# GpSimd makes layer 0's low weight halves, ahead of its scatter, through four staging slots

## The chip, the cores and the metric

The kernel runs on one core of a Trainium2 chip. The metric is device time in microseconds for one execution. Engines: PE is TensorE, DVE is VectorE, ACT is ScalarE, POOL is GpSimd, SP is SyncE, which here only issues DMAs. Before the change three runs took 720.42, 716.83 and 720.07 us, median 720.07.

## The reference, cut to what matters

Two layers, each `x = x + attention(norm(x)) * silu(ffn(norm(x)))`, on x of 16 batches of 512 rows of 128 (8192 rows). The feed-forward part sends every row to one of eight experts.

```python
xn = _layernorm(x, axis=-1)
s = _L0_attn_ref(xn, Wq, Wk, Wv)            # softmax attention, 512 x 512 scores per batch
g = _silu(_L0_ffn_ref(xn, gate_w, gate_b, w1, b1, w2, b2))
x = x + s * g
...
logits = flat_x @ gate_w + gate_b
_, topk_idx = jax.lax.top_k(logits, TOP_K)   # TOP_K = 2
e_star = jnp.max(topk_idx, axis=-1)          # the one expert of each row
for i in range(NUM_EXPERTS):                 # 8 experts, w1[i] 128 x 512, w2[i] 512 x 128
    h = jax.nn.gelu(flat_x @ w1[i] + b1[i], approximate=False)
    y = h @ w2[i] + b2[i]
    out = jnp.where((e_star == i)[:, None], y, out)
```

Layer 1 has the same shape with a linear attention (softplus features, 16 heads), a relu and a softmax gate.

## The kernel before, in words

**Precision.** PE multiplies f16 operands. Each f32 operand is held as a high half (its f16 rounding) and a low half (f32 value less high half, in f16), and a product is three matmuls: high by high, high by low, low by high (`product`, the lines 1153, 1154 and 1155 of the profile). So each expert weight needs a high and a low half: w1_16 and w2_16, for eight experts, 16 pieces of 128x512.

**How the weights of layer 0 are made.** POOL issues 16 casting DMAs (lines 396 and 397), which read f32 weights from memory and land as f16, the high halves. SP loads the same weights once more as f32 (line 272), piece by piece, into two slots of 128x512, `w_in`; these slots lie in the memory of `h16`, which the experts use later. DVE subtracts the high half from the f32 piece (line 707, `weights_low`) and counts `w_lo` up. SP reloads a slot when `w_lo` says that it is free. DVE does this twice in each attention batch from batch 6 to batch 13, so 16 times. PE waits for all 16 before its first expert tile.

**The stages of layer 0, in order.** First the norm: DVE takes statistics, ACT scales, DVE makes high and low halves of the rows (lines 776 and 778), PE transposes and computes the router's logits. Then DVE chooses each row's expert for the first half of the rows in twelve short chained operations (lines 828 to 845), and only then adds the bias to the logits of the last units (line 799), which frees the PSUM bank that PE needs for them; after that attention starts. Attention runs over 16 batches of four row blocks. For each block PE computes scores, transposes the exponentials (line 1242) and multiplies by the values; DVE takes the row maximum (line 953), a reciprocal (973) and the low half of the transposed block (975); ACT does the exponential and copies. The second half of the expert choice and the routing run on DVE between blocks of batches 0 to 5 and end in `pos` (line 915), the place of each row in the sorted order.

**The scatter.** When `pos` is there, POOL writes the rows to memory in sorted order by 64 indirect DMAs (line 410), beside attention. SP then waits for all of them and starts to load expert tiles (transposing DMAs of line 316, row numbers of line 318) into a ring of six.

**The experts.** 39 tiles of 256 rows: PE multiplies by w1, ACT applies gelu (line 621), DVE and ACT split the result in halves, PE multiplies by w2, DVE adds the bias (line 1087), and POOL scatters the result by two indirect DMAs a tile (line 421).

**Zero fill.** SP also fills the two buffers of sorted rows (one for each layer, 5 MB each) with padding rows, line 277, from a piece of SBUF. Both fills are issued early; the one for layer 1 stands behind the first two weight pieces.

Each engine runs its own instructions in the order of the program; what orders the engines among each other are semaphores.

Of the kernel before, what the change touches and what calls it, by code (L numbers as in the profile page):

```python
# [6 lines left out]
ALU = mybir.AluOpType  # L7
# [8 lines left out]
def past(engine, sem, value):  # L16

    if not (isinstance(value, int) and value <= 0):
        engine.wait_ge(sem, value)
# [18 lines left out]
def build(nc, x_d, wq_d, wk_d, wv_d, gate_w, gate_b, ew1, eb1, ew2, eb2, wqkv_d, router_w, router_b,  # L38
          fw1, fb1, fw2, fb2, out_d):
    NB, TB, D = x_d.shape  # L40
    E, _, FF = ew1.shape
    NH = 16
    DH = D // NH
    K = TB // P
# [26 lines left out]
    with ExitStack() as ctx:  # L71
# [3 lines left out]
        def sem(name):  # L75
# [8 lines left out]
        w1_16 = sb("w1_16", [P, E, 2, FF], F16)  # L84
        w2_16 = sb("w2_16", [P, E, 2, C, D], F16)
# [102 lines left out]

        NORM_STEPS = 5
        BESIDE = 3  # L190
        assert 2 * BESIDE + E == NB - 2

        NAMES = ["w_in0", "w_in1", "w_hi", "w_lo",
                 "stats", "norm_step", "r0", "newton", "rstd", "xn", "hi", "lo", "xt", "xts", "logits", "lg", "onehot", "routed", "rank",
# [1 line left out]
                 "up", "h", "h_hi", "h_hi_v", "h_lo", "down", "y_v"  # L196
                 ] + [f"{n}{r}" for n in ("ld", "st") for r in range(RING)]

        ONLY = [["t_mm", "t_hi", "t_lo", "v_mm", "v_hi", "v_lo", "score", "rmax", "expd", "rcp", "pt", "pt_hi",
                 "pt_lo", "pv", "att"],  # L200
                ["silu", "times_att", "added", "under_top", "gate_e"]]
        L = [{n: sem(f"{n}_{l}") for n in NAMES + ONLY[l]} for l in range(2)]
# [60 lines left out]
        @block.sync  # L263
        def _(sp_):
            def load_piece(l, n, slot):

                w1, w2 = ((ew1, ew2), (fw1, fw2))[l]
                if n % 2:
                    dst, src = w_in[:, slot, :].rearrange("p (c d) -> p c d", c=C), w2[n // 2].rearrange("(c p) d -> p c d", p=P)
                else:  # L270
                    dst, src = w_in[:, slot, :], w1[n // 2]
                sp_.dma_start(dst, src).then_inc(L[l][f"w_in{slot}"], 16)

            def fill_rows(l):

                n = PADS[l] * ROW // 2
                sp_.dma_start(rows_d[l].bitcast(I32).rearrange("(p a r) d -> p a (r d)", p=P, a=1).rearrange(
                    "p a (c n) -> p (a c) n", n=n),
                    pad_rows[:, 0:PADS[l], :].rearrange("p (o r) n -> p o (r n)", o=1).to_broadcast(
                        [P, PER // PADS[l], n])).then_inc(s_zeroed[l], 16)  # L280

            def load_b2(l):
                sp_.dma_start(b2[:, :, :].rearrange("p e d -> p (e d)"),
                              (eb2, fb2)[l].rearrange("(o e) d -> o (e d)", o=1).to_broadcast([P, E * D])).then_inc(s_b2, 16)

            sp_.dma_start(unit(x_sb, 0), unit_rows(x_d, 0)).then_inc(s_x[0], 16)
            for i, w in enumerate((wq_d, wk_d, wv_d)):
                sp_.dma_start(wsmall[:, i, :], w).then_inc(s_small, 16)
            sp_.dma_start(wsmall[:, 3:6, :], wqkv_d.rearrange("(g o) d -> o g d", g=3)).then_inc(s_small, 16)
            for l, (w, b) in enumerate(((gate_w, gate_b), (router_w, router_b))):  # L290
                sp_.dma_start(rw32[:, l, :], w).then_inc(s_small, 16)
                sp_.dma_start(rbias[:, l, :], b.rearrange("(o e) -> o e", o=1).to_broadcast([P, E])).then_inc(s_small, 16)
            for l, b in enumerate((eb1, fb1)):
                sp_.dma_start(b1_rows[l * E * C:(l + 1) * E * C, :], b.rearrange("e (c p) -> (e c) p", p=P)).then_inc(
                    s_small, 16)
            for u in range(1, NU):
                sp_.dma_start(unit(x_sb, u), unit_rows(x_d, u)).then_inc(s_x[u], 16)
            sp_.wait_ge(s_const, 2)
            fill_rows(0)
            load_b2(0)  # L300
            def load_pieces(l):
                for n in range(2 * E):

                    past(sp_, L[l]["w_lo"], n - 1)
                    load_piece(l, n, n % 2)
                    if l == 0 and n == 1:
                        fill_rows(1)
            load_pieces(0)

            def experts(l):  # L310
                def step(s):

                    j, r = s // RING, s % RING
                    src = rows_d[l][s * TS:s * TS + TS]
                    past(sp_, L[l]["up"], 2 * (s - RING + 1))
                    sp_.dma_start_transpose(xgt[:, r, :, :], src[:, 0:2 * D]).then_inc(L[l][f"ld{r}"], 16)
                    past(sp_, L[l][f"st{r}"], 32 * j)
                    sp_.dma_start(ids[:, r, :].unsqueeze(2),
                                  src[:, 2 * D:ROW].bitcast(U32).rearrange("(t p) n -> p t n", p=P),
                                  allow_slow_non_contiguous=True).then_inc(L[l][f"ld{r}"], 16)  # L320
                for i in range(4):
                    sp_.wait_ge(L[l][f"scat{i}"], 16 * NT // 4)
                for s in range(MT):
                    step(s)

                for r in range(RING):
                    sp_.wait_ge(L[l][f"st{r}"], 32 * len(range(r, MT, RING)))

            def load_y(l, u, slot, loaded):

                src = y_d[l][bass.ds(u * KU * P, KU * P)] if not isinstance(u, int) else \
                    y_d[l][u * KU * P:(u + 1) * KU * P]
                sp_.dma_start(slot, src.rearrange("(k p) d -> p k d", p=P)).then_inc(loaded, 16)  # L333

            experts(0)
            for u in range(NU):
                load_y(0, u, y_all[u], y_in(0, u)[0])
            load_b2(1)
            load_pieces(1)
            experts(1)  # L340

            def store(h):
                u, i = h // 2, h % 2
                sp_.wait_ge(FIN["added"], h + 1)
                sp_.dma_start(out_d[h].rearrange("(k p) d -> p k d", p=P),
                              unit(x_sb, u)[:, K * i:K * i + K]).then_inc(s_out[i], 16)

            for u in range(NU):
                load_y(1, u, y_all[u], y_in(1, u)[0])
            for h in range(NB):  # L350
                store(h)
            for i in range(2):
                sp_.wait_ge(s_out[i], 16 * NU)
# [3 lines left out]
        def _(pool):  # L357
            g = nc.gpsimd
# [34 lines left out]
            def weights_high(l, w1, w2):  # L393

                for e in range(E):
                    g.dma_start(w1_16[:, e, 0, :], w1[e]).then_inc(L[l]["w_hi"], 16)
                    g.dma_start(w2_16[:, e, 0, :, :], w2[e].rearrange("(c p) d -> p c d", p=P)).then_inc(
                        L[l]["w_hi"], 16)

            def scatter(l):  # L400

                pool.wait_ge(L[l]["routed"], 3)
                pool.wait_ge(s_zeroed[l], 16)
                pool.wait_ge(s_const, 18)
                pool.wait_ge(L[l]["hi"], NU)
                pool.wait_ge(L[l]["lo"], NU)

                for t in range(NT):
                    past(pool, L[l][f"scat{t % 4}"], 16 * (t // 4))
                    g.indirect_dma_start(rows_d[l][:, :], bass.IndirectOffsetOnAxis(pos[:, t:t + 1], 0),  # L410
                                         xn16[:, t, :], None).then_inc(L[l][f"scat{t % 4}"], 16)
# [13 lines left out]
            for u in range(NU):  # L425
                pool.wait_ge(s_x[u], 16)
            weights_high(0, ew1, ew2)
            scatter(0)
            experts(0)
            pool.wait_ge(L[1]["added"], NU)  # L430
# [241 lines left out]
        def _(dve):  # L672
# [265 lines left out]
            def attention():  # L938
# [25 lines left out]
                def body(b, j, p):  # L964
                    for q in range(K):
                        u = K * b + q
                        if within(u + 2, NT):
                            row_max(u + 2, (q + 2) % K)
                        if q == 0 and within(b + 1, NB):
                            t_low(b + 1, 1 - p)  # L970
                        dve.wait_ge(S["expd"], u + 1)
                        past(dve, S["att"], u - 3)
                        v.reciprocal(rden[:, q:q + 1], rsum[:, q:q + 1]).then_inc(S["rcp"], 1)
                        dve.wait_ge(S["pt_hi"], u + 1)
                        v.tensor_tensor(pt16[:, q % 2, 1, :, :],  # L975
                                        bank[:, 4 + q % 2, :].rearrange("p (k n) -> p k n", k=K),
                                        pt16[:, q % 2, 0, :, :], ALU.subtract).then_inc(S["pt_lo"], 1)
                        if q == 2 and within(b + 1, NB):
                            v_low(b + 1, 1 - p)
                        if q % 2 and (not isinstance(b, int) or 2 * BESIDE <= b < 2 * BESIDE + E):  # L980
                            weights_low(0, b - 2 * BESIDE, q // 2, q // 2, b - 2 * BESIDE + 1)
                        if isinstance(u, int) and u in beside:
                            beside[u]()
                        if isinstance(b, int) and b == 2 * BESIDE - 1 and q == K - 1:
                            dve.wait_ge(L[0]["w_hi"], 16 * 2 * E)
                in_pairs(dve, NB, body, peeled=BESIDE)

            def linear_attention():
# [425 lines left out]
```

## Time and profile before

| what | value |
|---|---|
| three runs | 720.42, 716.83, 720.07 us, median 720.07 |
| profiled execution | 716.48 us, span 714.7 us |
| PE busy | 497.6 us (70%) |
| DVE busy | 530.0 us (74%) |
| ACT busy | 511.8 us (72%) |
| POOL busy | 327.2 us (46%) |
| mean granted clock of TensorE | 0.899 |
| DMA | 69.08 MB |

The profiled execution's own time is 1.8 us more than its span, and 3.6 us under the median of the three runs. The span is the time from the first to the last instruction; all times of the trace count from its start. No engine is busy the whole time, so the time is set by a chain that passes from engine to engine, and what an operation is worth depends on which engine is waited for where it stands.

### The profile page before, as it was taken

To read this page: it belongs to the slowest core of one execution; us is meant where nothing else is said; L and a number is where in the kernel's file an instruction comes from. 1 tells how busy PE (TensorE), PEld (TensorE's weight loads), DVE (VectorE), ACT (ScalarE), POOL (GpSimd) and SP (SyncE) were. 2 spreads that over 40 slices of the span, in tenths; PEclk is the share of its full clock that TensorE was granted. 3 is DMA by queue.
4 is the path that set the end of the run, shared out by engine and by line. 5 is a ranking of instruction groups with operands and counts; after the bars stand their busy time and mean duration, and the time that the engine had idled before them with its cause. 6 is when DMAs were issued, how large, how long until landed. Compare 5 with 4: busy or idle time off the path is not lost.

```text
span 714.7 us, 18067 instructions
## 1 busy us (share of the span) xinstructions
PE 497.6 (70%) x5427; PEld 408.3 (57%) x5428; DVE 530.0 (74%) x1216; ACT 511.8 (72%) x1145; POOL 327.2 (46%) x338
## 2 busy tenths in 40 slices
PE   1247889999997989899201364777777989989700
PEld 0135666777776878798201351545445878879600
DVE  3866979999984767577259858799998776767648
ACT  3995777888886767577358864699997766767535
POOL 2600000777761767576400320777750466667710
PEclk9999999999998999999755565799999999999955
DMA  8997000233313334333370270222223243433289
GB/s 223 341 279 174 1 1 1 65 116 108 107 49 62 86 74 85 69 81 75 96 202 0 30 91 15 81 83 92 92 66 60 48 77 77 82 74 85 48 207 262
DMA packets 134521, 69.08 MB, mean 97 GB/s; under 512 B 79194, under 2 KB 126368, under 8 KB 134464
## 3 DMA queue, kind: packets, MB, share of 16 engines
q1 hardware_dynamic: 114624, 47.28, 27.2%
q0 software_dynamic: 19840, 21.07, 12.5%
q8 instruction: 32, 0.52, 0.3%
q14 instruction: 25, 0.20, 0.1%
HBM read 30.93 MB, written 33.18 MB: 90 GB/s over the span
## 4 chain that ended last, share of the span: by engine, by line
DVE 26%; PE 17%; POOL 17%; issue 16%; ACT 11%; DMA 7%; SPq 2%; DVEq 2%; POOLq 0%; ACTq 0%
POOL sorted_rows L410 9%; POOL experts_y L421 7%; PE bank L1153 6%; PE bank L1154 5%; PE bank L1155 5%; DMA experts_y<-prob,ids 4%; ACT tv L465 3%; DVE ss L996 3%; ACT slots L474 3%; DMA w<-experts_y 2%; DVE stats L729 2%; SPq L333 1%; DVE w L1120 1%; DVE x_sb L1127 1%; DVE pt L975 1%
## 5 line engine op out<-in xcount | busy, mean ns | idle before, releaser
L421 POOL DMA_INDIRECT experts_y<-prob,ids x156 | 167.7, 1075 | 120.2 <-DVE prob L1087 76.3
L410 POOL DMA_INDIRECT sorted_rows<-xn,pos x128 | 133.6, 1044 | 160.6 <-DVE pos L915 122.2
L621 ACT ACTIVATE pt<-bank,b 128x256 f32<-128x256 f32 x312 | 122.7, 474 | 70.7 <-PE bank L1155 52.4
L1153 PE MATMUL bank<-w,h 128*128 x624 | 120.5, 221 | 4.8 <-DVE h L1081 4.7
L1154 PE MATMUL bank<-w,h 128*128 x624 | 118.1, 221 | 0.0
L1155 PE MATMUL bank<-w,h 128*128 x624 | 118.1, 221 | 0.0
L1153 PE MATMUL bank<-xgt,w 128*128 128x256 f16 x312 | 86.5, 277 | 17.5 <-issue 7.0
L1155 PE MATMUL bank<-xgt,w 128*128 128x256 f16 x312 | 86.7, 278 | 0.0
L1154 PE MATMUL bank<-xgt,w 128*128 128x256 f16 x312 | 86.7, 278 | 0.0
L1153 PEld LDWEIGHTS bank<-w,h 128*128 128x128 f16 x624 | 61.5, 99 | 14.0 <-issue 11.9
L1077 DVE CAST h<-pt 128x512 f16<-128x512 f32 x78 | 35.1, 450 | 41.9 <-ACT pt L621 41.1
L1178 PE MATMUL bank<-ident,xn 128*128 128x128 f16 x256 | 28.4, 310 | 53.8 <-DVE xn L778 53.8
L1081 DVE TENSOR_TENSOR h<-pt,h 128x512 f16<-128x512 f32 x78 | 54.0, 692 | 15.7 <-ACT h L628 13.7
L1154 PEld LDWEIGHTS bank<-w,h 128*128 128x128 f16 x624 | 61.3, 98 | 5.1 <-issue 0.3
L1155 PEld LDWEIGHTS bank<-w,h 128*128 128x128 f16 x624 | 61.4, 98 | 0.0
L1178 PEld LDWEIGHTS bank<-ident,xn 128*128 128x128 f16 x256 | 26.4, 147 | 54.5 <-DVE xn L778 54.5
L1079 DVE TENSOR_TENSOR h<-pt,h 128x512 f16<-128x512 f32 x78 | 54.6, 700 | 2.7
L628 ACT ACTIVATE h<-pt 128x512 f16<-128x512 f32 x78 | 49.2, 630 | 4.2
L1087 DVE TENSOR_TENSOR prob<-bank,b 128x256 f32<-128x256 f32 x78 | 32.8, 421 | 24.4 <-DMA experts_y<-prob,ids 23.9
L1153 PE MATMUL bank<-tv,pt 128*128 128x128 f16 x256 | 46.4, 220 | 6.1 <-DVE pt L975 5.4
L975 DVE TENSOR_TENSOR pt<-bank,pt 128x512 f16<-128x512 f32 x64 | 43.7, 682 | 7.6 <-ACT pt L544 6.7
L953 DVE TENSOR_REDUCE nmax<-bank 128x1 f32<-128x512 f32 x64 | 44.0, 687 | 6.1 <-PE bank L1155 4.8
(197 smaller groups left out, 1456.1 us busy)
## 6 DMA issues: line engine op xcount, KB each, us to landing
sorted_rows<-slots SPq DMA_DIRECT2D x2, 5031.0 KB, 31.4
w<-experts_y SPq DMA_DIRECT2D x16, 512.0 KB, 7.2
x_sb<-in_L_attn_x SPq DMA_DIRECT2D x8, 512.0 KB, 7.0
h<-in_L_ffn_w SPq DMA_DIRECT2D x16, 256.0 KB
h<-in_L_ffn_W SPq DMA_DIRECT2D x16, 256.0 KB, 2.8
out<-x_sb SPq DMA_DIRECT2D x16, 256.0 KB, 3.4
experts_y<-prob,ids POOLq DMA_INDIRECT x156, 2.5
w<-in_L_ffn_w POOLq DMA_DIRECT2D x16, 128.0 KB, 24.1
```

Of the source, the lines that this page charges most:

```text
L410: g.indirect_dma_start(rows_d[l][:, :], bass.IndirectOffsetOnAxis(pos[:, t:t + 1], 0), xn16[:, t, :], None).then_inc(L[l][f"scat{t % 4}"], 16)
L421: g.indirect_dma_start(y_d[l][:, :], bass.IndirectOffsetOnAxis(ids[:, r, t:t + 1], 0), y_sb[:, s % 2, t, :], None, bounds_check=NT * P - 1 ...
L621: a.activation(h32[:, g, c * TS:c * TS + TS], bank[:, 2 + 2 * (r % 2) + g, c * TS:c * TS + TS], ACT.Gelu if l == 0 else ACT.Relu, bias=b1[ ...
L628: a.activation(h16[:, r % 2, 0, 2:4, :].rearrange("p c n -> p (c n)"), h32[:, 1, :], ACT.Copy).then_inc(S["h_hi"], 1)
L953: v.tensor_reduce(nmax[:, q:q + 1], bank[:, q, :], AX.X, ALU.max, negate=True).then_inc(S["rmax"], 1)
L975: v.tensor_tensor(pt16[:, q % 2, 1, :, :], bank[:, 4 + q % 2, :].rearrange("p (k n) -> p k n", k=K), pt16[:, q % 2, 0, :, :], ALU.subtract ...
L1079: v.tensor_tensor(lo[:, 0, :], h32[:, 0, :], hi[:, 0, :], ALU.subtract).then_inc(S["h_lo"], 1)
L1081: v.tensor_tensor(lo[:, 1, :], h32[:, 1, :], hi[:, 1, :], ALU.subtract).then_inc(S["h_lo"], 1)
L1153: pe.matmul(out, left(0), right(0), start=start, stop=False)
L1154: pe.matmul(out, left(0), right(1), start=False, stop=False)
L1155: return pe.matmul(out, left(1), right(0), start=False, stop=stop)
L1178: m = pe.transpose(dst[:, h, k, :], hl[:, i * K + k, h, :], ident16[:])
```

## The change

The 16 subtractions of layer 0 leave DVE's attention loop. POOL does them with `tensor_tensor`, after its casting DMAs have all landed and before its scatter. The f32 pieces get four slots instead of two, which is all of `h16`. SP's fill of layer 1's buffer now stands behind all 16 pieces, not behind the second. SP also waits for the last step of the routing before it loads tiles, since those overwrite the routing's scratch memory. Layer 1's subtractions stay on DVE, with two slots.

```diff
-        ONLY = [["t_mm", ...
+        ONLY = [["w_in2", "w_in3", "t_mm", ...
...
             def load_pieces(l):
+                slots_of_pieces = (4, 2)[l]
                 for n in range(2 * E):
 
-                    past(sp_, L[l]["w_lo"], n - 1)
-                    load_piece(l, n, n % 2)
-                    if l == 0 and n == 1:
-                        fill_rows(1)
+                    past(sp_, L[l]["w_lo"], n - slots_of_pieces + 1)
+                    load_piece(l, n, n % slots_of_pieces)
             load_pieces(0)
+            fill_rows(1)
...
+                sp_.wait_ge(L[l]["routed"], 4)
                 for i in range(4):
                     sp_.wait_ge(L[l][f"scat{i}"], 16 * NT // 4)
...
+            def weights_low(l):
+
+                pool.wait_ge(L[l]["w_hi"], 16 * 2 * E)
+                for n in range(2 * E):
+                    e = n // 2
+                    t = (w1_16, w2_16[:].rearrange("p e h c d -> p e h (c d)"))[n % 2][:, e, :, :]
+                    pool.wait_ge(L[l][f"w_in{n % 4}"], 16 * (n // 4 + 1))
+                    g.tensor_tensor(t[:, 1, :], w_in[:, n % 4, :], t[:, 0, :], ALU.subtract).then_inc(L[l]["w_lo"], 1)
...
             weights_high(0, ew1, ew2)
+            weights_low(0)
             scatter(0)
...
-                        if q % 2 and (not isinstance(b, int) or 2 * BESIDE <= b < 2 * BESIDE + E):
-                            weights_low(0, b - 2 * BESIDE, q // 2, q // 2, b - 2 * BESIDE + 1)
                         if isinstance(u, int) and u in beside:
                             beside[u]()
-                        if isinstance(b, int) and b == 2 * BESIDE - 1 and q == K - 1:
-                            dve.wait_ge(L[0]["w_hi"], 16 * 2 * E)
```

On POOL, in layer 0, before (w_16 are the halves, the two L39x rows the last casting DMAs):

```order
L396 DMA w_16<-in_L_ffn_w 128x512
L397 DMA w_16<-in_L_ffn_w 128x4x128
L410 DMA sorted_rows<-xn,pos 9984x258 x64
L421 DMA experts_y<-prob,ids 8192x128 x78
L396 DMA w_16<-in_L_ffn_W 128x512
```

And now (h is the memory in which the f32 pieces lie):

```order
L396 DMA w_16<-in_L_ffn_w 128x512
L397 DMA w_16<-in_L_ffn_w 128x4x128
L407 TENSOR_TENSOR w_16<-h,w_16 128x512 x16
L419 DMA sorted_rows<-xn,pos 9984x258 x64
L430 DMA experts_y<-prob,ids 8192x128 x78
```

Sixteen subtractions stand between the last casting DMA and the first row of the scatter.

On DVE, inside the attention loop, four row blocks of one batch before (pt is the low half of a block, tv the low halves of t and of the values, nmax the row maximum):

```order
L975 TENSOR_TENSOR pt<-bank,pt 128x512
L706 ISA
L707 ISA
L707 REGISTER_ALU
L707 TENSOR_TENSOR w_16<-h,w_16 128x512
L951 REGISTER_ALU
L953 TENSOR_REDUCE nmax<-bank 128x1
L973 RECIPROCAL rden<-rsum 128x1
L975 TENSOR_TENSOR pt<-bank,pt 128x512
L947 TENSOR_TENSOR tv<-bank,tv 128x512
```

And now:

```order
L985 TENSOR_TENSOR pt<-bank,pt 128x512
L961 REGISTER_ALU
L963 TENSOR_REDUCE nmax<-bank 128x1
L983 RECIPROCAL rden<-rsum 128x1
L985 TENSOR_TENSOR pt<-bank,pt 128x512
L957 TENSOR_TENSOR tv<-bank,tv 128x512
```

The subtraction and its register work are gone from between two row blocks; nothing else changes its place.

On SP, behind the fill of layer 0's buffer (the first row; b is the second bias), before:

```order
L277 DMA sorted_rows<-slots 1664x1x774
L283 DMA b<-in_L_ffn_b 128x1024
L272 DMA h<-in_L_ffn_w 128x512
L272 DMA h<-in_L_ffn_w 128x4x128
L277 DMA sorted_rows<-slots 3328x1x387
```

And now the end of the weight pieces, 16 of which stand ahead of layer 1's fill:

```order
L271 DMA h<-in_L_ffn_w 128x512
L271 DMA h<-in_L_ffn_w 128x4x128
L276 DMA sorted_rows<-slots 3328x1x387
L315 DMA_TRANSPOSE xgt<-sorted_rows 128x2x256
L317 DMA ids<-sorted_rows 128x2x1
```

The fill (5 MB) now waits until POOL has done its thirteenth subtraction.

## Rows read from the trace of the kernel before

**Rows 1.** The page's chain that ended last: shares of the span by line.
```profile
POOL sorted_rows L410 9%; POOL experts_y L421 7%; PE bank L1153 6%; PE bank L1154 5%; PE bank L1155 5%; DMA experts_y<-prob,ids 4%; ACT tv L465 3%; DVE ss L996 3%; ACT slots L474 3%; DMA w<-experts_y 2%; DVE stats L729 2%; SPq L333 1%; DVE w L1120 1%; DVE x_sb L1127 1%; DVE pt L975 1%
```

**Rows 2.** The scatter, the window 124.9 to 213: xcount, busy us, mean ns.
```profile
L410 POOL DMA_INDIRECT sorted_rows<-xn,pos x64 | 68.6, 1072 | 111.5 <-DVE pos L915 92.3 <-issue 19.2
```

**Rows 3.** Timeline of DVE and POOL: start us, length us, engine, line.
```profile
136.31 0.68 DVE L707 TENSOR_TENSOR w<-h,w 128x512 f32 x1
136.46 1.38 POOL L410 DMA_INDIRECT sorted_rows<-xn,pos  x1 [0.30 <-issue]
138.14 0.97 POOL L410 DMA_INDIRECT sorted_rows<-xn,pos  x1 [0.30 <-issue]
...
211.74 0.97 POOL L410 DMA_INDIRECT sorted_rows<-xn,pos  x1 [0.31 <-issue]
```

**Rows 4.** PE's timeline: the transposes of three row blocks in a row.
```profile
191.82 0.60 PE L1242 MATMUL bank<-ident,prob 128*128 128x128 f32 x4
193.58 0.60 PE L1242 MATMUL bank<-ident,prob 128*128 128x128 f32 x4
195.44 0.60 PE L1242 MATMUL bank<-ident,prob 128*128 128x128 f32 x4
```

**Rows 5.** PE's timeline at the handover: last attention product, first two expert tiles.
```profile
214.86 0.22 PE L1153 MATMUL bank<-tv,pt 128*128 128x128 f16 x1 [0.61 <-ACT slots L525]
...
217.64 0.28 PE L1153 MATMUL bank<-xgt,w 128*128 128x256 f16 x1 [1.95 <-DMA ids<-sorted_rows]
...
221.40 0.39 PE L1153 MATMUL bank<-xgt,w 128*128 128x256 f16 x1 [1.63 <-DMA ids<-sorted_rows]
```

**Rows 6.** ACT's timeline there: first gelu of the first and second tile.
```profile
218.68 0.84 ACT L621 ACTIVATE pt<-bank,b 128x256 f32<-128x256 f32 x2 [1.23 <-PE bank L1155]
...
223.00 0.84 ACT L621 ACTIVATE pt<-bank,b 128x256 f32<-128x256 f32 x2 [1.59 <-PE bank L1155]
```

**Rows 7.** Casting DMAs and zero fills, issue to landing; DMA by window.
```profile
L397 POOL DMA_DIRECT2D w<-in_L_ffn_w x8: 767/798/922, 22.6 to 31.7; - x8
...
DMA to landing us min/median/max: 3.2/10.3/35.3
...
DMA to landing us min/median/max: 22.2/31.4/40.6
...
45.00:55.00 10.00, 3.71 (x70) 3.63 (x71) 5.51 (x16) 9.91 (x16) 0.00 (x0) 1.00 1.21 283
```

**Rows 8.** Groups of DVE's instructions, window 53 to 64.2, and a wait in 57:72.
```profile
L778 DVE TENSOR_TENSOR xn<-tv,xn 128x1024 f16<-128x1024 f32 x2 | 2.5, 1226 | 0.1
...
L776 DVE CAST xn<-tv 128x1024 f16<-128x1024 f32 x2 | 1.4, 690 | 0.0
L830 DVE TENSOR_TENSOR xgt<-xgt,from_last 128x256 f32<-128x256 f32 x2 | 0.9, 426 | 0.1
...
L828 DVE TENSOR_REDUCE best<-lg 128x32 f32<-128x256 f32 x2 | 0.8, 415 | 0.0
...
PE bank L1153 <- DVE lg L799: 1.6, 1, 1.6
```

**Rows 9.** POOL's timeline near the start: elementwise operations on 16 and 128 columns.
```profile
5.13 0.20 POOL L388 TENSOR_SCALAR_AFFINE_SELECT headcol<-headcol 128x16 f32<-128x16 f32 x1
5.28 0.29 POOL L390 CAST ident<-ident 128x128 f16<-128x128 f32 x1
```

**Rows 10.** DVE and POOL in the experts: start us, length us.
```profile
236.28 0.54 DVE L1077 CAST h<-pt 128x512 f16<-128x512 f32 x1 [0.23 <-ACT pt L621]
236.85 0.75 DVE L1079 TENSOR_TENSOR h<-pt,h 128x512 f16<-128x512 f32 x1
...
236.88 0.98 POOL L421 DMA_INDIRECT experts_y<-prob,ids  x1 [0.31 <-issue]
...
239.30 0.43 DVE L1077 CAST h<-pt 128x512 f16<-128x512 f32 x1 [0.21 <-ACT pt L621]
239.76 0.69 DVE L1079 TENSOR_TENSOR h<-pt,h 128x512 f16<-128x512 f32 x1
```

More of the change, by code:

```diff
@@ L190, in build @@
         BESIDE = 3
-        assert 2 * BESIDE + E == NB - 2
         NAMES = ["w_in0", "w_in1", "w_hi", "w_lo",
@@ L197, in build @@
                  ] + [f"{n}{r}" for n in ("ld", "st") for r in range(RING)]
-        ONLY = [["t_mm", "t_hi", "t_lo", "v_mm", "v_hi", "v_lo", "score", "rmax", "expd", "rcp", "pt", "pt_hi",
+        ONLY = [["w_in2", "w_in3", "t_mm", "t_hi", "t_lo", "v_mm", "v_hi", "v_lo", "score", "rmax", "expd", "rcp", "pt", "pt_hi",
                  "pt_lo", "pv", "att"],
```

## The prediction

> **What bounds the kernel now.** I read the page's chain first: the costliest line on it is POOL's scatter of layer 0 and 1, with 9% of the span [rows 1]. So in layer 0, where the scatter runs beside attention, two things end at nearly the same moment: attention on PE, and the scatter, whose rows the experts need. Then I read the timelines of POOL, PE and ACT around the handover, and last DVE's groups and the DMA windows between 45 and 65 us, where the new work will stand.
>
> The scatter: 64 indirect DMAs, the first at 124.9 us right behind `pos`, the last at 211.74, mean 1072 ns, with 0.30 us before each [rows 2, 3]. An undisturbed one takes 0.97 + 0.30 = 1.27 us. One that begins while a subtraction of line 707 runs on DVE takes 1.38 and more: the one at 136.46 began 0.15 us into a subtraction of 0.68 us [rows 3]. 63 steps at 1.27 are 80.2 us; they took 86.8. The surplus of 6.6 us is 0.41 for each of the 16 subtractions of the loop, the same amount by which the row shown is longer. POOL waits while DVE subtracts.
>
> Attention: the transposes of three row blocks start at 191.82, 193.58 and 195.44 [rows 4]. The step of 1.86 us has a subtraction of DVE in it, the one of 1.76 us has not. They differ by 0.10 us although DVE does 0.68 us more work in one of them, so DVE is not the pace; PE is, which has no wait in either row.
>
> The handover: PE starts its last attention product at 214.86, is done 1.95 us before 217.64, thus at 215.69, and waits for tile 1 until 217.64. Ready at 219.77, it waits 1.63 us more for tile 2 [rows 5]. ACT would be ready for the first gelu at 217.45 and for that of tile 2 at 221.41, and starts at 218.68 and 223.00 [rows 6].
>
> **What the change takes away.** (1) The scatter loses 6.6 us: its last row starts at 205.1, and tiles load while attention still runs. (2) Attention: 8 batches at 0.10 us is 0.8 us. The 10.9 us that leave DVE (16 x 0.68 [rows 3]) give no more, by the same rows [rows 4]; between 0 and 2 us are possible, I take 0.8. (3) The handover: PE is free at 214.9 and finds its tiles there. ACT is free at 217.45 - 0.8 = 216.65, and the first half tile needs 218.68 - 217.64 = 1.04 us of PE, so is there at 215.9: gelu 1 starts at 216.65, 2.0 earlier. ACT needs 221.41 - 218.68 = 2.73 us for a tile, so gelu 2 starts at 219.4, where PE's product is long there (214.9 + 2.13 + 1.60 = 218.6). That is 223.00 - 219.4 = 3.6 us earlier, the 0.8 included. From there the experts run as before. Least: 0.8, if another wait takes the place of the loads. Most: 5, if ACT's and PE's next tiles also close up. I take 3.6.
>
> **What the change adds.** (4) POOL's subtractions wait for all casting DMAs. These landed up to 35.3 us after issue, so at 31.7 + 35.3 = 67.0; the slower zero fill took 40.6 [rows 7]. Both share saturated DMA engines (283 GB/s in 45 to 55 us [rows 7]). The 5 MB fill of layer 1 goes behind the pieces, 17.8 us at that rate; two more 0.26 MB pieces come in, 1.9 us. So the castings are done at 67.0 - 17.8 + 1.9 = 51 us. The fill itself now runs in a stretch without DMA work long before the scatter and costs nothing; only layer 1 needs it.
>
> (5) One subtraction on POOL is not in the trace. Its nearest rows: 0.20 us for 16 columns, 0.29 for 128 [rows 9], 0.8 ns a column, so 0.60 for 512 with one input. With two inputs read one after the other the column part doubles, 1.0 us. I take 0.8. Sixteen need 13 to 16 us, from 51 to 64 or 67. They are far from holding up the scatter at 124.9 us: that slack is over 55 us.
> The Trainium skill has a price for it: GPSIMD Engine Reference, § 3.1, measured 4497 ns for a two-input add of 2048 f32 columns, so an estimated 1.1 us for 512. The trace has no row that tests it. With it the sum below would be 3.6 more.
>
> (6) What lies beside them. From 53.1 to 64.2 us DVE runs back to back: two casts, two low halves, then the twelve operations of the expert choice, of which four are reductions of 0.42 us and eight have two inputs in SBUF [rows 8]. There is no slack behind it: PE waits 1.6 us for the logits' bias that stands at its end [rows 8], and attention starts with that. Whatever DVE loses here, all of layer 0 loses, `pos` and scatter too.
> Does DVE lose? POOL waits for DVE's two-input operations (above). In the other direction, an indirect DMA of POOL, which reads only its 128 row numbers, begins at 236.88, and the cast and subtraction of DVE beside it take 0.54 and 0.75 us; three microseconds later, alone, 0.43 and 0.69 [rows 10]. So DVE pays too, a little, for a little reading. A POOL subtraction reads 1024 elements a partition. If the two engines take turns, each of DVE's 4 + 8 operations waits for one POOL subtraction: 12 x 0.8 = 9.6, less the four reductions during which POOL gets on by itself, 4 x 0.41 = 1.6. That is 8.0 us. Bounds: 0, if DVE never waits for long; 12 x 1.0 = 12 us at most. I take 8.0.
> The Trainium skill, SBUF — State Buffer, § Who interferes with whom, says that a DVE instruction with two SBUF inputs and a GpSimd instruction that reads SBUF share a port, and that the second to issue fully blocks until the first is done. The trace agrees for POOL behind DVE, at 0.41 us in each of 16 cases. By this rule the change is a loss, by the sum without it a gain.
>
> **The sum.** -3.6 + 8.0 = +4.4 us. The profiled execution of 716.48 us (span 714.7 and 1.8 around it) would become 720.9. It was 3.6 below the median of the three runs, so the median goes from 720.07 to 724.5.
>
> **The rivals.** A measurement of this kernel tells about 0.5%, 3.6 us, from no change.
>
> R1, no turns: DVE's operations go first, or POOL releases what they share between pieces, and the choice ends at 64.2 as now. For it: DVE's lengthening by 0.06 to 0.11 us is all that the trace shows [rows 10]. Against it: POOL's 0.41 us for DVE's work is a full wait [rows 3]. Then the time is 720.07 - 3.6 = 716.5, down to 715 with the most of (3).
>
> R2, late castings: they do not speed up by the whole 17.8 us, as their own element count and not the bytes limits them, and land after 60 us. Then only the last operations of the choice meet a POOL subtraction, four or five at 0.8 us, and later attention's, which read PSUM, meet none. For it: the castings of layer 0 were issued by 32 us and the least landed in 3.2, the last in 35.3 [rows 7]. Against: they shared the engines with a fill that is gone. About +3.5 - 3.6, so 720.
>
> R3, the change doesn't do what it says: DVE's low halves of attention (line 975) and POOL's rows collide as well, and the scatter keeps its 1.38 us a row. Then nothing of (1) and (3) comes and (6) stays: 720.07 + 8.0 - 0.8 = 727.3. Against it: rows beside line 975 take 0.97 us.
>
> The forecast decides against R1 from 0.3 us a collision on: 12 x 0.3 = 3.6 eats the gain.
>
> **How the numbers follow.** Forecast 724.5: 0.40. R1: 0.34. R2: 0.19. R3: 0.07. Slower by over 0.5% (above 723.7) is most of the forecast, which is spread from 721 to 728, 0.36, and most of R3, 0.06: 0.42. Faster by over 0.5% (below 716.5) is two thirds of R1, since it has 716.5 at its dear end and 715 at its cheap one: 0.24. The rest is within: 0.34. The range reaches from R1 with its best handover, 714.5, to the forecast with 12 us of collisions, 720.07 - 3.6 + 12 = 728.5. The forecast's own range is 721 to 728.5.
>
> **What would show each step.** (1) The scatter's 64 rows all near 0.97 us, 80 us from first to last. (2) PE's steps 1.76 us in all of batches 6 to 13. (3) No wait of PE for row numbers at the first two tiles. (4) POOL's first subtraction near 51 us; near 60 or later is R2. (5) The spacing of POOL's subtractions where DVE is idle. (6) The window from DVE's last scaling to line 799: 11.1 us now, 19 by the forecast, 11 by R1; and the first exponential of attention and `pos` shifted by the same amount. The prediction is wrong if DVE's two-input operations keep their 0.42 and 1.23 us and their spacing while POOL subtracts.

## The result: slower by 1.6%

The changed kernel takes 729.8 us (median of 4 runs, 728.59 to 733.56) against 719.79 us before (4 runs, 716.83 to 720.42). The ratio is 1.0156, 95% interval 1.0108 to 1.0204, so the loss is 8 to 15 us. The profiled execution took 730.64 us, its span is 728.9; it was one of the slower of its kernel, that of before the fastest of its own, so their difference of 14.2 us is more than the change is worth.

The page's chain that ended last, shares of the span by line, after the change:

```profile
PE bank L1159 10%; PE bank L1160 10%; PE bank L1161 9%; DMA experts_y<-prob,ids 4%; POOL experts_y L430 3%; ACT tv L475 3%; PE bank L1248 3%; ACT slots L484 2%; DVE ss L1002 2%; ACT pt L631 2%; DMA w<-experts_y 2%; DVE stats L739 2%; DVE h L1087 1%; SPq L333 1%; DVE w L1126 1%
```

The scatter, which headed this list before with 9% [rows 1], is gone from it. So the change did what it says there. POOL's timeline shows both ends of the new work (start us, length us; x is how many instructions a line merges):

```profile
52.57 7.83 POOL L407 TENSOR_TENSOR w<-h,w 128x512 f16<-128x512 f32 x7 [20.10 <-DMA w<-in_L_ffn_w]
60.94 13.75 POOL L407 TENSOR_TENSOR w<-h,w 128x512 f16<-128x512 f32 x9 [0.53 <-DMA h<-in_L_ffn_w]
137.22 1.05 POOL L419 DMA_INDIRECT sorted_rows<-xn,pos  x1 [62.54 <-DVE pos L925]
...
217.53 0.97 POOL L419 DMA_INDIRECT sorted_rows<-xn,pos  x1 [0.30 <-issue]
236.60 1.13 POOL L430 DMA_INDIRECT experts_y<-prob,ids  x1 [18.10 <-DVE prob L1093]
```

The subtractions begin at 52.6 us and end at 74.7: the first seven 1.12 us apart, the last nine, beside DVE's two-input operations, 1.53. The scatter now takes 217.53 - 137.22 = 80.3 us from its first row to its last, 86.8 before [rows 3], but it begins 12.3 us later. DVE's timeline in the stretch that decides:

```profile
52.89 7.85 DVE L777 TENSOR_SCALAR tv<-x_sb,nw_y,shift 128x128 f32<-128x128 f32 x8
60.78 0.69 DVE L786 CAST xn<-tv 128x1024 f16<-128x1024 f32 x1
61.50 2.06 DVE L788 TENSOR_TENSOR xn<-tv,xn 128x1024 f16<-128x1024 f32 x1
63.48 1.64 DVE L786 CAST xn<-tv 128x1024 f16<-128x1024 f32 x1
65.16 2.06 DVE L788 TENSOR_TENSOR xn<-tv,xn 128x1024 f16<-128x1024 f32 x1
67.13 0.41 DVE L838 TENSOR_REDUCE best<-lg 128x32 f32<-128x256 f32 x1
67.58 0.93 DVE L839 TENSOR_TENSOR xgt<-lg,best 128x256 f32<-128x256 f32 x1
68.54 1.26 DVE L840 TENSOR_TENSOR xgt<-xgt,from_last 128x256 f32<-128x256 f32 x1
69.83 0.42 DVE L841 TENSOR_REDUCE expert<-xgt 128x32 f32<-128x256 f32 x1
...
76.02 0.35 DVE L809 TENSOR_TENSOR lg<-bank,rbias 128x64 f32<-128x64 f32 x2
```

The same two ends before the change (the rows between them are [rows 8]):

```profile
53.07 2.13 DVE L767 TENSOR_SCALAR tv<-x_sb,nw_y,shift 128x128 f32<-128x128 f32 x8
...
64.10 0.35 DVE L799 TENSOR_TENSOR lg<-bank,rbias 128x64 f32<-128x64 f32 x2
```

The low halves went from 1.23 to 2.06 us, an operation of the choice from 0.42 to 1.26, the reductions kept their 0.42. The eight scalings in the first row (x times the norm's scale plus its shift, 128 rows at a time), 2.13 us before, take 7.85. The first of the two casts kept its 0.69 us: it began while POOL waited for a weight piece. The second, beside a subtraction, took 1.64. The last row is 11.9 us late, and what hangs on it with it: `pos` 12.3, PE's last attention product 227.17 instead of 214.86, 12.3.

### The profile page after: what moved, and what is told of

Its sections match the earlier page's. It is cut to its first block, busy times and chain, and to the rows that moved or that the text cites. A ratio compares the mean times of both kernels' runs of the same rounds, so it can differ in the third digit from the quotient of the medians.

```text
span 728.9 us, 18040 instructions
## 1 busy us (share of the span) xinstructions
PE 502.4 (69%) x5427; PEld 412.6 (57%) x5428; DVE 534.5 (73%) x1200; ACT 512.3 (70%) x1145; POOL 338.6 (46%) x354
## 4 chain that ended last, share of the span: by engine, by line
PE 33%; DVE 27%; ACT 14%; issue 12%; DMA 6%; POOL 3%; SPq 2%; DVEq 1%; ACTq 0%; POOLq 0%
PE bank L1159 10%; PE bank L1160 10%; PE bank L1161 9%; DMA experts_y<-prob,ids 4%; POOL experts_y L430 3%; ACT tv L475 3%; PE bank L1248 3%; ACT slots L484 2%; DVE ss L1002 2%; ACT pt L631 2%; DMA w<-experts_y 2%; DVE stats L739 2%; DVE h L1087 1%; SPq L333 1%; DVE w L1126 1%
## 5 line engine op out<-in xcount | busy, mean ns | idle before, releaser
L430 POOL DMA_INDIRECT experts_y<-prob,ids x156 | 165.5, 1061 | 132.3 <-DVE prob L1093 86.7
L419 POOL DMA_INDIRECT sorted_rows<-xn,pos x128 | 125.5, 981 | 130.8 <-DVE pos L925 92.4
L1159 PE MATMUL bank<-xgt,w 128*128 128x256 f16 x312 | 86.8, 278 | 14.5 <-issue 10.8
```

The source lines that it names most:

```text
L430: g.indirect_dma_start(y_d[l][:, :], bass.IndirectOffsetOnAxis(ids[:, r, t:t + 1], 0), y_sb[:, s % 2, t, :], None, bounds_check=NT * P - 1 ...
L1159: pe.matmul(out, left(0), right(0), start=start, stop=False)
```

## The experiments

Experiments 4, 5 and 6 have a single execution each, so their argument goes by the trace and not by the time.

**1. Wait for the first choice.** POOL subtracts only when VectorE has chosen the experts of the first half of the rows.

```diff
                 pool.wait_ge(L[l]["w_hi"], 16 * 2 * E)
+                pool.wait_ge(L[l]["onehot"], 1)
```

> The changed kernel, but GpSimd's subtractions also wait until VectorE has finished the choice of the experts for the first half of the rows. Theory A (VectorE and GpSimd take turns, and only the stretch from 53 to 64 us matters): the choice ends at 64.1 us as before the change, attention starts on time, the subtractions run from about 64 to 83 us and meet at most six operations with two SBUF inputs of the second choice, under 3 us. The gain at the handover stays: 716 to 720 us. Rival B (the loss is the later zero fill and the order of the DMAs): the fill stays late here, so the time stays near 730 us. Rival C (a subtraction on GpSimd costs wherever it runs beside VectorE): the wait moves with it, 12 us are lost between 64 and 90 us, near 730 us.

Measured: 719.29 us (10 runs) against 719.45 (25 runs), ratio 0.9998, interval 0.9967 to 1.0030. The whole loss is gone, with the late fill still in place: B falls, and C with it, since the 12 us did not come back between 64 and 90 us. DVE's and POOL's timelines:

```profile
52.88 2.13 DVE L778 TENSOR_SCALAR tv<-x_sb,nw_y,shift 128x128 f32<-128x128 f32 x8
...
64.13 5.60 POOL L408 TENSOR_TENSOR w<-h,w 128x512 f16<-128x512 f32 x5 [31.69 <-DVE onehot L856]
...
77.12 1.36 DVE L840 TENSOR_TENSOR xgt<-lg,best 128x256 f32<-128x256 f32 x1
78.51 1.26 DVE L841 TENSOR_TENSOR xgt<-xgt,from_last 128x256 f32<-128x256 f32 x1
...
87.07 0.42 DVE L840 TENSOR_TENSOR xgt<-lg,best 128x256 f32<-128x256 f32 x1
```

The scalings are back at 2.13 us. The subtractions last until 83.2, and four operations of the second choice meet them and take up to 1.36 us; at 87 us, with POOL quiet, the same line takes 0.42. `pos` came 4.0 us later than before the change, and that is what ate the gain. The four operations account for 2.8 us of it, as A allowed. Another 1.3 us stand ahead of them: from the bias addition at the end of the first choice to the start of the second passed 12.8 us instead of 11.45. There PE's products took longer, as experiment 3 shows.

**2. The fill back in its old place.**

```diff
                     load_piece(l, n, n % slots_of_pieces)
+                    if l == 0 and n == 1:
+                        fill_rows(1)
             load_pieces(0)
-            fill_rows(1)
```

> The changed kernel with the zero fill of layer 1's buffer back behind the second weight piece. Theory A: the casting DMAs land at 67 to 70 us again, so GpSimd subtracts from there to 88 us, past the stretch from 53 to 64 us; the choice ends at 64.1 us, and the time is as in the run before this one, 716 to 720 us. Then it was the earlier landing of the weights, which the moved fill brought, that put the subtractions beside the critical stretch. Rival C: near 730 us.

Measured: 720.62 us against 719.45, ratio 1.0027, interval 0.9992 to 1.0062.

```profile
69.51 18.58 POOL L408 TENSOR_TENSOR w<-h,w 128x512 f16<-128x512 f32 x16 [36.38 <-DMA w<-in_L_ffn_w]
```

The castings landed at 69.5 us, the stretch from 53 to 64 us stayed clear, and the second choice was hit instead: `pos` is 4.8 us late, 3.5 of it in that choice. The one line that moved the fill brought the castings 17 us forward, and with them the subtractions right onto DVE's chain. Without it the change would have cost nothing to be told from zero.

**3. No low halves at all.** Zeros for layer 0's low halves, no f32 loads.

```diff
+            for e in range(E):
+                g.memset(w1_16[:, e, 1, :], 0.0).then_inc(L[0]["w_lo"], 1)
+                g.memset(w2_16[:, e, 1, :, :], 0.0).then_inc(L[0]["w_lo"], 1)
...
             weights_high(0, ew1, ew2)
-            weights_low(0)
...
-            load_pieces(0)
             fill_rows(1)
```

> The low halves of layer 0's weights are left out (zeros, set by GpSimd in its idle time near 6 us), and so are the f32 loads that they need. Nobody subtracts. This bounds what taking the 16 subtractions off VectorE can give. Theory A: attention keeps its 8.45 us a batch, the scatter's last row starts at 205.1 us, the first result row of the experts goes out 3.4 us earlier than before the change, at 224.3. If that comes through to the end, 716.4 us; if the experts' stage gives it back (the first result came 8.9 us late in the changed kernel and the last 12.0), 719.5 us.

Measured: 716.05 us against 719.45, ratio 0.9956, interval 0.9927 to 0.9986. So much were the subtractions worth on DVE: 3.2 us of the time (1.0 to 5.3 by the interval), of 10.9 us of work. The first result leaves DVE at 223.91, 2.5 us earlier than before the change, the last of layer 0 2.0 us earlier. Expected were 3.4; 0.9 is missing, since `pos` itself came 0.9 later. The windows from the end of the first choice to the start of the second show where, before the change and in this run (five busy times and counts, PE's first; then the granted clock, the DMA share and GB/s):

```profile
64.10:75.50 11.40, 9.16 (x86) 5.43 (x86) 5.43 (x13) 5.27 (x12) 0.00 (x0) 1.00 0.13 23
64.00:76.50 12.50, 10.30 (x86) 5.67 (x86) 5.43 (x14) 4.68 (x11) 0.00 (x0) 0.60 0.07 8
```

PE needs 1.1 us more for the same 86 products, with a granted clock of 0.60 for 1.00, so for most of the stretch at its lower level, 1.2 GHz. DVE is as busy as before, and POOL does nothing. In all eleven traces the stretch is as much longer as PE's busy time in it; the clock is at 0.59 to 0.64 in six of the seven in which PE was busy for over 9.5 us, and 1.00 in the seventh, experiment 4; in the other four it is 1.00 or, once, 0.71. Why it fell stays open. In the changed kernel this is the 0.4 us by which `pos` is later than the choice.

**4. Wait for the rows' low halves.** As 1, with `pool.wait_ge(L[l]["lo"], NU)`: the subtractions begin with the choice.

> The changed kernel, but GpSimd's subtractions wait until VectorE has made the low halves of all rows (59.0 us), so they begin with the choice of the experts. Theory A: the eight scalings and the casts keep 2.1 and 0.7 us; of the choice all eight two-input operations collide. In the changed kernel one that follows another such operation took 0.83 us longer, one that follows a reduction 0.4: 4 x 0.83 + 4 x 0.4 = 4.9 us, so the choice ends at 69 us and the span is 4.9 - 3.4 = 1.5 us more than before the change, up to 4.6 if the experts give the gain back. Rival D (only the scalings lose): the choice ends at 64.1 us.

Measured in one run: 724.69 us, span 723.0, beside a median of before of 719.45. DVE's timeline:

```profile
52.81 2.13 DVE L778 TENSOR_SCALAR tv<-x_sb,nw_y,shift 128x128 f32<-128x128 f32 x8
...
60.39 1.26 DVE L841 TENSOR_TENSOR xgt<-xgt,from_last 128x256 f32<-128x256 f32 x1
61.69 0.42 DVE L842 TENSOR_REDUCE expert<-xgt 128x32 f32<-128x256 f32 x1
62.14 0.81 DVE L846 TENSOR_TENSOR xgt<-from_last,expert 128x256 f32<-128x256 f32 x1
62.98 1.26 DVE L847 SCALAR_TENSOR_TENSOR lg<-xgt,lg 128x256 f32<-128x256 f32 x1
...
67.92 1.31 DVE L856 TENSOR_TENSOR onehot<-expert,from_last 128x256 f16<-128x256 f32 x1
```

All eight two-input operations are longer, the choice ends at 69.2 us, 5.1 after its old end; A said 4.9. The scalings, casts and low halves are as before the change. D falls. `pos` is 5.8 us late.

**5. Halves of a subtraction.** Each of POOL's operations in two of 256 columns, at the changed kernel's place.

```diff
-                    g.tensor_tensor(t[:, 1, :], w_in[:, n % 4, :], t[:, 0, :], ALU.subtract).then_inc(L[l]["w_lo"], 1)
+                    g.tensor_tensor(t[:, 1, 0:FF // 2], w_in[:, n % 4, 0:FF // 2], t[:, 0, 0:FF // 2], ALU.subtract)
+                    g.tensor_tensor(t[:, 1, FF // 2:FF], w_in[:, n % 4, FF // 2:FF], t[:, 0, FF // 2:FF],
+                                    ALU.subtract).then_inc(L[l]["w_lo"], 1)
```

> The changed kernel with each subtraction on GpSimd split in two of 256 columns, 32 in all, at the same place. Theory A (turns: one operation of VectorE waits for one of GpSimd): a scaling waits for about 0.6 us instead of 1.1, so the eight scalings take about 4.5 us instead of 7.85, and each operation of the choice waits 0.3 to 0.4 instead of 0.8, but now all eight are met: in all 6 to 8 us between 53 us and the end of the choice instead of 12, 725 us. Rival E (the two share a bandwidth, so what counts is the sum of elements): the loss stays at 12 us, 730 us.

Measured in one run: 728.14 us, beside a median of before of 721.42 on that chip. This time alone, 6.7 us over before, would not decide between A and E, whose 725 and 730 were counted from a faster before. DVE and POOL:

```profile
52.98 4.84 DVE L779 TENSOR_SCALAR tv<-x_sb,nw_y,shift 128x128 f32<-128x128 f32 x8
...
64.05 0.78 DVE L842 TENSOR_TENSOR xgt<-xgt,from_last 128x256 f32<-128x256 f32 x1
...
57.70 0.66 POOL L408 TENSOR_TENSOR w<-h,w 128x256 f16<-128x256 f32 x1
```

The same elements in shorter operations: the scalings take 0.61 us each instead of 0.98, the operation shown (line 840 of the changed kernel) 0.78 instead of 1.26, and the bias at the end of the choice came at 70.77, 6.7 us late instead of 11.9. E falls. What an operation of DVE pays follows the length of one operation of POOL: a two-input one 0.84 us beside subtractions of 1.15, 0.36 beside halves of 0.66. It is less than that length where part of POOL's operation has passed: in the changed kernel DVE's operation of 68.54 us began 0.35 us into one of POOL's. Scalings get through one for each operation of POOL: eight took as long as seven subtractions (7.8 us), and here as long as 7.7 halves.

**6. Write only, and read.** A memset of the low half in the place of each subtraction, and in another run a copy of the f32 piece (one input). The memset:

> The changed kernel with a memset of the low half (zeros, f16, 512 columns) in the place of each subtraction, so GpSimd writes SBUF but doesn't read it; the low halves are left out. Theory A with a shared read side: operations of VectorE with two SBUF inputs (0.42 us in the choice, 1.23 us for the rows' low halves) keep their length; the scalings and casts, which read one tensor and run at two elements a cycle where measured (a cast of 1024 elements takes 0.69 us, a two-input operation of 1024 1.23), may still wait. Rival F (any operation of GpSimd blocks any of VectorE's that works only in SBUF): the choice is longer too, by up to 0.4 us an operation.

The copy:

> The changed kernel with a copy of the f32 piece (one input, 512 columns, to f16) in the place of each subtraction; the low halves are wrong, a copy of the weights. It is about as short as the memset of the run before (0.52 us), but it reads SBUF. Theory A (what collides is GpSimd's reading): VectorE's two-input operations in the choice are longer again wherever they meet a copy, by 0.2 to 0.4 us, and the scalings take 0.4 us or more each instead of 0.27; 2 to 5 us lost before attention. Rival G (the memsets did no harm because they were short and had gaps between them): no operation is longer here either, and the choice ends at 64.1 us.

Measured in one run each: 718.23 us with the memset, beside a median of before of 721.42, and 718.98 with the copy, beside one run of before of 722.32. DVE and POOL, first with the memset:

```profile
53.04 2.35 DVE L777 TENSOR_SCALAR tv<-x_sb,nw_y,shift 128x128 f32<-128x128 f32 x8
...
63.27 0.42 DVE L841 TENSOR_REDUCE second<-xgt 128x32 f32<-128x256 f32 x1
63.72 0.19 DVE L851 TENSOR_TENSOR expert<-expert,second 128x32 f32<-128x32 f32 x1
...
62.66 0.52 POOL L407 MEMSET w<- 128x512 f16 x1 [0.24 <-DMA h<-in_L_ffn_w]
63.34 0.53 POOL L407 MEMSET w<- 128x512 f16 x1 [0.17 <-DMA h<-in_L_ffn_w]
```

and with the copy:

```profile
53.05 3.23 DVE L777 TENSOR_SCALAR tv<-x_sb,nw_y,shift 128x128 f32<-128x128 f32 x8
...
62.11 0.71 DVE L840 TENSOR_TENSOR xgt<-xgt,from_last 128x256 f32<-128x256 f32 x1
...
64.76 0.61 POOL L407 CAST w<-h 128x512 f16<-128x512 f32 x1 [0.55 <-DMA h<-in_L_ffn_w]
```

With 16 memsets of 0.52 us, most of which wait for the load of a piece, no two-input operation of DVE is longer, and the eight scalings lose 0.2 us in all. With 16 copies of 0.61 us, hardly longer, the choice is hit again (0.71 for 0.42), the scalings lose 1.1 us, and the one-hot at the choice's end starts at 66.81 instead of 63.76. F and G fall: what DVE's two-input operations wait for is POOL's reading of SBUF. Of the scalings' loss most goes with the reading too, since both kernels have four operations of POOL back to back beside them; 0.2 us of it is left with writing alone.

**7. Two versions that avoid both choices.** Two gates: eight subtractions after the first choice, eight after the second.

```diff
                 pool.wait_ge(L[l]["w_hi"], 16 * 2 * E)
+                pool.wait_ge(L[l]["onehot"], 1)
                 for n in range(2 * E):
+                    if n == E:
+                        pool.wait_ge(L[l]["onehot"], 2)
```

> As in the run that waits for the first choice, but only the first eight subtractions follow it (64 to 73.5 us); the other eight wait until the second choice is done (about 87 us) and run to 97 us, where VectorE has few operations with two SBUF inputs. Theory A: neither choice is longer than before the change, the places of the rows are there at 124 to 125 us, and the time is that of the run without low halves, ratio 0.9956: 716.3 us. Rival C (cost wherever GpSimd subtracts beside VectorE, row maxima and PSUM operations too): 4 us lost as in the run that waits for the first choice, 719.5 us.

And all sixteen after the second choice, `pool.wait_ge(L[l]["onehot"], 2)` alone:

> All sixteen subtractions wait for the second choice (about 87 us) and run to 106 us. Theory A: both choices as before the change; only a few routing operations with SBUF inputs stand in 87 to 106 us, under 1 us lost: 716.3 to 717 us. Rival C: 719.5 us or more.

Measured, 7 runs each beside 12 of before: 716.17 and 716.34 us against 721.42, ratios 0.9916 (0.9887 to 0.9946) and 0.9918 (0.9886 to 0.9951). Both are faster than the kernel before, and so than the changed one. The ratios are better than the 0.9956 that A took over from experiment 3; by their intervals the gain is at least 3.9 and 3.5 us, and only these lower ends come near the 3.5 us that the first result shows below. In the second:

```profile
87.03 15.71 POOL L408 TENSOR_TENSOR w<-h,w 128x512 f16<-128x512 f32 x14 [54.62 <-DVE onehot L856]
...
224.17 1.13 POOL L431 DMA_INDIRECT experts_y<-prob,ids  x1 [18.18 <-DVE prob L1094]
```

`pos` starts at 123.84, before the change at 123.93, and the first result row goes out at 224.17 instead of 227.70. Fourteen subtractions take 1.12 us each beside row maxima, reciprocals and subtractions that read PSUM. These are not longer either: the row maximum keeps its 0.69 us and the low half of line 975 its 0.67 to 0.69, and from the end of the second choice to `pos` pass 37.38 us, before the change 37.37. C falls.

## Why the prediction was wrong

The direction and the mechanism of the turns were right; the time, 724.5 with a range to 728.5, was too low. The step that failed is (6), the sum of the collisions, which left out eight operations; the rest moved little. Step by step, in the profiled pair:

- **(1) The scatter.** Forecast 80 us from first to last row, measured 80.3. Right. The 0.41 us "in each of 16 cases" is a mean: the sixteen rows took 1.30 to 1.46 us, so waited 0.33 to 0.49.
- **(2) Attention.** Forecast 0.8 us less, measured nothing. The first row maximum of batches 8 and 9, before and after:

```profile
145.37 0.69 DVE L953 TENSOR_REDUCE nmax<-bank 128x1 f32<-128x512 f32 x1
153.82 0.69 DVE L953 TENSOR_REDUCE nmax<-bank 128x1 f32<-128x512 f32 x1
```

```profile
157.28 0.69 DVE L963 TENSOR_REDUCE nmax<-bank 128x1 f32<-128x512 f32 x1
165.73 0.69 DVE L963 TENSOR_REDUCE nmax<-bank 128x1 f32<-128x512 f32 x1
```

A batch takes 8.45 us with and without DVE's 1.36 us of subtractions. Laying the step of 1.86 us to a subtraction, because one stood beside it, was wrong: the changed kernel has the same step (205.89 to 207.75) without one.
- **(3) The handover.** `pos` and the first result's bias addition, before and after:

```profile
123.93 0.69 DVE L915 TENSOR_REDUCE pos<-xgt 128x64 uint32<-128x512 f32 x1
226.42 0.42 DVE L1087 TENSOR_TENSOR prob<-bank,b 128x256 f32<-128x256 f32 x1
```

```profile
136.25 0.69 DVE L925 TENSOR_REDUCE pos<-xgt 128x64 uint32<-128x512 f32 x1
235.31 0.42 DVE L1093 TENSOR_TENSOR prob<-bank,b 128x256 f32<-128x256 f32 x1
```

The distance is 102.49 us before the change, and 99.05 to 99.08 in the changed kernel and all nine other versions. So 3.4 us gained, with 2.8 forecast (3.6 less the 0.8 of attention). PE's first expert product waits for no load any more, only 0.55 us for its own issue, and ACT's first gelu follows its table load without a wait:

```profile
228.55 0.28 PE L1159 MATMUL bank<-xgt,w 128*128 128x256 f16 x1 [0.55 <-issue]
...
228.49 1.28 ACT L640 ACT_TABLE_LOAD   x1
229.78 1.57 ACT L631 ACTIVATE pt<-bank,b 128x256 f32<-128x256 f32 x4
```

- **(4) The castings.** Forecast at 51 us, seen at 52.4: the subtractions began at 52.57. R2 is out. The fill's move did this, as experiment 2 shows.
- **(5) One subtraction.** I took 0.8 us and 1.0 at most, from one-input rows. It takes 1.15 us (spacing 1.12). The Trainium skill's figure in GPSIMD Engine Reference, § 3.1, gave an estimate of 1.1: this case's trace now agrees with it. The sum went by rows of other operations, which were too cheap.
- **(6) The collisions.** Forecast 8.0 us from twelve operations; measured 76.02 - 64.10 = 11.9. The twelve cost less than forecast: casts and low halves went from 3.7 us to 6.35, the choice from 5.1 to 8.9, together 6.4. An operation behind another two-input one waits about 0.83 us, one behind a reduction about 0.4, as POOL gets on meanwhile, and the last two came after POOL was done. But the eight scalings, 5.7 us, were not in the sum at all. They stood in the window, ahead of the rows that [rows 8] show, and neither the text nor the sum has them. The window could have told: from 53.07 to 64.10 are 11.0 us, and the sixteen operations listed for it begin only at 55.23. The sign for (6) makes the same slip, since it gives 11.1 us from the last scaling, where they run from the first. The scalings pay the same turn: 0.98 us each instead of 0.27, 5.7 us that the sum put at nothing. **This is the term that failed.** With them at the forecast's own 0.8 the time would have been 724.5 + 8 x 0.8 = 730.9, near the 729.8 measured, but partly by luck: that is 14.4 us of collisions, and 11.9 were seen.
- **The sum.** By the measured terms it is 11.9 + 0.4 - 3.4 = 8.9 us at the first result (0.4 is the slower stretch of PE from experiment 3). The medians differ by 10.0; the other 1.1 lie within the noise. So even the 12 us of collisions at the top of the range were about used up. Two slips in the arithmetic changed nothing: R1's best handover gives 715.1 and not 714.5, and two thirds of its 0.34 are 0.23.
- **R1** (no turns) fell. **R3** fell in its first half, since the scatter did get shorter.
- **What came on top.** The bias addition of the first tile is 8.9 us late, that of the last 12.0. The 3.1 us went at the first two turns of the experts' loop, ahead of its tiles 13 and 25, where PE stands idle for 3.0 to 3.4 us before the change and after. The windows behind the first turn and over the second, of the changed kernel (the value before the DMA share is the granted clock):

```profile
267.00:277.00 10.00, 10.00 (x98) 8.73 (x97) 5.32 (x10) 6.03 (x14) 3.92 (x5) 0.74 0.30 66
305.00:316.00 11.00, 8.47 (x77) 7.45 (x78) 4.05 (x8) 4.37 (x10) 4.92 (x6) 0.69 0.35 75
```

and behind both turns before the change:

```profile
258.00:268.00 10.00, 10.00 (x120) 8.80 (x121) 6.70 (x12) 6.83 (x16) 5.91 (x6) 1.00 0.32 74
297.00:307.00 10.00, 10.00 (x111) 8.85 (x109) 5.57 (x11) 6.70 (x15) 5.41 (x6) 0.83 0.35 74
```

The clock fell to its lower level (1.2 GHz) for part of both stretches after the change, of one before it. In the experiments the stage from first to last tile took 118.8 to 121.7 us, without order: 121.7 in one of the two best versions, 119.0 in the other. So nothing ties it to the change, and it is part of why single executions differ by 3 us. What decides whether the clock falls at a turn stays open, and so do 2.2 us that the profiled execution lost in layer 1.

On the rule weighed in the prediction: by the Trainium skill, SBUF — State Buffer, § Who interferes with whom, the second to issue is blocked until the first is done. The runs agree, with a price that follows the length of POOL's operation (experiment 5) and, for two-input operations, its reading as the condition (experiment 6). The same section counts `tensor_scalar` and casts among the operations that can take the shared side. Here both lengthened beside a subtraction, the scalings from 0.27 to 0.98 us and a cast from 0.69 to 1.64; whoever had let the section decide would have counted the scalings too.

## What to carry to other kernels

Before work goes to GpSimd because it is idle, list what VectorE does in the same microseconds: here each operation with two SBUF inputs, and each scaling or cast from SBUF to SBUF, waited for most of one operation of GpSimd that reads SBUF (0.7 to 0.95 us beside subtractions of 1.12). Add up all that stand in the window and see that they fill it. Beside operations that read PSUM the same work was free; here a wait on one semaphore made the difference between 1.6% slower and 0.8% faster. And a DMA that is moved away can bring other work forward onto a chain that was clear.

## What the runs showed of the hardware

- VectorE and GpSimd took turns one operation at a time: eight scalings of 0.27 us took 7.85 us beside seven subtractions of 1.12, and GpSimd was not slowed by them. Two-input operations of VectorE did slow it: nine subtractions beside them stood 1.53 us apart.
- The price followed the length of GpSimd's operation: 0.98 us a scaling beside 1.12, 0.61 beside 0.63; 1.26 us a two-input operation of 256 columns beside 1.15, 0.78 beside 0.66, 0.42 alone.
- Memsets on GpSimd, which write and don't read, cost the two-input operations nothing and eight scalings 0.2 us together.
- An indirect DMA of GpSimd waits for a two-input operation of VectorE too: 16 of 64 rows of the scatter took 1.30 to 1.46 us instead of 0.97, and none in the changed kernel.
